# Counting and first layer of a two-layer graph network: which blocks of a chunk ScalarE copies out of PSUM and which VectorE casts

## The diff under test

The split of a chunk's seven source blocks is turned around. VectorE casts three blocks (0 to 2, `cnt3`) and ScalarE makes the fp32r copy of four (3 to 6, `cnt4`). The parts of a chunk were blocks 0-1, 2-3, 4-5 and 6; they are now 0-1, 2, 3-4 and 5-6. The one-hot operations are of three and then four blocks, the add behind count 1 is of four blocks, and the last add is of one. The semaphores are renamed; which events they count is the same.

```diff
@@ -964,10 +964,11 @@
         def first_layer(W, bias):
             cb = ExitStack()
             with cb:
-                NA, NO = G * G * 2 * P, (CH - G) * G * 2 * P
+                H = CH - G
+                NA, NO = H * G * 2 * P, (CH - H) * G * 2 * P
                 area = sb("b_area", [P, NA + NO + 2 * CH * GC], bf16, cb)
-                ohe = [area[:, 0:NA].rearrange("p (i w n) -> p i w n", w=2 * G, i=G),
-                       area[:, NA:NA + NO].rearrange("p (i w n) -> p i w n", w=2 * G, i=CH - G)]
+                ohe = [area[:, 0:NA].rearrange("p (i w n) -> p i w n", w=2 * G, i=H),
+                       area[:, NA:NA + NO].rearrange("p (i w n) -> p i w n", w=2 * G, i=CH - H)]
                 blk = [area[:, NA + NO + i * CH * GC:NA + NO + (i + 1) * CH * GC].rearrange(
                     "p (i n) -> p i n", n=GC) for i in range(2)]
                 gT = area[:, :].bitcast(f32)[:, 0:NBP * P]
@@ -981,11 +982,11 @@
                 pG = [ps(f"b_pG{i}", [P, GC], cb) for i in range(2)]
                 table_pe, table_act, table_dve, table_done = table_parts("t1", W, (*pG, *pO))
 
-                PART = ((0, 2), (2, 2), (4, 2), (6, 1))
+                PART = ((0, 2), (2, 1), (3, 2), (5, 2))
                 NPT = len(PART)
-                (b_ids, b_oh4, b_oh3, b_mm, b_ev, b_ex, b_cast, b_agg4, b_agg3, b_dma0, b_dma1,
+                (b_ids, b_ohc, b_ohx, b_mm, b_ev, b_ex, b_cast, b_aggc, b_aggx, b_dma0, b_dma1,
                  b_hs, b_own, b_sc, b_out, b_self) = (
-                    sem("b_" + n) for n in ("ids", "oh4", "oh3", "mm", "ev", "ex", "cast", "agg4", "agg3",
+                    sem("b_" + n) for n in ("ids", "ohc", "ohx", "mm", "ev", "ex", "cast", "aggc", "aggx",
                                             "dma0", "dma1", "hs", "own", "sc", "out", "self"))
                 b_dma = (b_dma0, b_dma1)
 
@@ -1016,7 +1017,7 @@
                                 .unsqueeze(3).to_broadcast([P, CH, nj * 2, 2])).then_inc(b_ids, 1)
 
                         def hot(g, c, p, nj, u, made):
-                            n, i0 = (G, CH - G)[u], u * G
+                            n, i0 = (H, CH - H)[u], u * H
                             k = (g * NCH + c) * NPT
                             wait(dve, b_mm, k - 2 if u == 0 else k)
                             if nj == G:
@@ -1040,8 +1041,8 @@
                         def cast(g, c, p, nj):
                             n = g * NCH + c
                             dve.wait_ge(b_ev, n * NPT + 2)
-                            wait(dve, b_agg4, n)
-                            nc.vector.tensor_copy(cnt4[:, :, 0:nj * P], blk[p][:, 0:G, 0:nj * P]).then_inc(b_cast, 1)
+                            wait(dve, b_aggc, n)
+                            nc.vector.tensor_copy(cnt3[:, :, 0:nj * P], blk[p][:, 0:H, 0:nj * P]).then_inc(b_cast, 1)
 
                         def scaled(g, q, nj):
                             wait(dve, b_own, g - 1)
@@ -1061,8 +1062,8 @@
                                 scale_sum(g - 1, 1 - q, G)
                             ids(g, c, p, nj)
                             dve.wait_ge(b_ids, g * NCH + c + 1)
-                            hot(g, c, p, nj, 0, b_oh4)
-                            hot(g, c, p, nj, 1, b_oh3)
+                            hot(g, c, p, nj, 0, b_ohc)
+                            hot(g, c, p, nj, 1, b_ohx)
                             if not first:
                                 cast(*before(g, c, nj)[:2], 1 - p, before(g, c, nj)[2])
                         with dve.If(flag > 0):
@@ -1126,26 +1127,26 @@
                         def count(g, c, t, nj):
                             n = g * NCH + c
                             i0, w = PART[t]
-                            u = i0 // G
-                            pe.wait_ge((b_oh4, b_oh3)[u], n + 1)
+                            u = i0 // H if i0 < H else 1
+                            pe.wait_ge((b_ohc, b_ohx)[u], n + 1)
                             wait(pe, b_ev, n * NPT + t - 1)
                             if t < 2:
                                 wait(pe, b_ex, n * 2 - 1 + t)
                             for i in range(w):
                                 for j in range(nj):
                                     last = nc.tensor.matmul(pA[t % 2][:, i, j * P:(j + 1) * P],
-                                                            ohe[u][:, i0 - u * G + i, 2 * j, :],
-                                                            ohe[u][:, i0 - u * G + i, 2 * j + 1, :],
+                                                            ohe[u][:, i0 - u * H + i, 2 * j, :],
+                                                            ohe[u][:, i0 - u * H + i, 2 * j + 1, :],
                                                             start=True, stop=True)
                             last.then_inc(b_mm, 1)
 
                         def add(g, q, c, nj, i0, i1):
-                            t = cnt4 if i0 < G else cnt3
+                            t, o = (cnt3, 0) if i0 < H else (cnt4, H)
                             for i in range(i0, i1):
                                 for part in range(2):
                                     last = nc.tensor.matmul(
-                                        pO[q][:, 0:nj * P], gr[:, c * CH + i, part, :], t[:, i % G, 0:nj * P],
-                                        start=c == 0 and i == G and part == 0, stop=False, skip_group_check=True)
+                                        pO[q][:, 0:nj * P], gr[:, c * CH + i, part, :], t[:, i - o, 0:nj * P],
+                                        start=c == 0 and i == H and part == 0, stop=False, skip_group_check=True)
                             return last
 
                         def chunk(g, q, c, p, nj, first):
@@ -1165,12 +1166,12 @@
                             if cb_ == 0:
                                 wait(pe, b_sc, gb - 1)
                             pe.wait_ge(b_ex, nb * 2 + 2)
-                            add(gb, qb, cb_, njb, G, CH).then_inc(b_agg3, 1)
+                            add(gb, qb, cb_, njb, H, CH).then_inc(b_aggx, 1)
                             count(g, c, 2, nj)
                             pe.wait_ge(b_cast, nb + 1)
                             add(gb, qb, cb_, njb, 0, 2)
                             count(g, c, 3, nj)
-                            add(gb, qb, cb_, njb, 2, G).then_inc(b_agg4, 1)
+                            add(gb, qb, cb_, njb, 2, H).then_inc(b_aggc, 1)
                             if c == 0:
                                 pe.wait_ge(b_hs, gb + 1)
                                 own(qb, njb, False).then_inc(b_own, 1)
@@ -1180,9 +1181,9 @@
                             each(pe, chunk)
                             nb = NG * NCH - 1
                             pe.wait_ge(b_ex, nb * 2 + 2)
-                            add(NG - 1, 0, NCH - 1, 1, G, CH).then_inc(b_agg3, 1)
+                            add(NG - 1, 0, NCH - 1, 1, H, CH).then_inc(b_aggx, 1)
                             pe.wait_ge(b_cast, nb + 1)
-                            add(NG - 1, 0, NCH - 1, 1, 0, G).then_inc(b_agg4, 1)
+                            add(NG - 1, 0, NCH - 1, 1, 0, H).then_inc(b_aggc, 1)
                             pe.wait_ge(b_hs, NG)
                             own(0, 1, False).then_inc(b_own, 1)
                         with pe.Else():
@@ -1207,10 +1208,10 @@
                                 act.wait_ge(b_mm, n * NPT + t + 1)
                                 nc.scalar.activation(blk[p][:, i0:i0 + w, 0:nj * P], pA[t % 2][:, 0:w, 0:nj * P],
                                                      ACT.Copy).then_inc(b_ev, 1)
-                                if i0 >= G:
-                                    if i0 == G:
-                                        wait(act, b_agg3, n)
-                                    nc.scalar.activation(cnt3[:, i0 - G:i0 - G + w, 0:nj * P],
+                                if i0 >= H:
+                                    if i0 == H:
+                                        wait(act, b_aggx, n)
+                                    nc.scalar.activation(cnt4[:, i0 - H:i0 - H + w, 0:nj * P],
                                                          pA[t % 2][:, 0:w, 0:nj * P], ACT.Copy).then_inc(b_ex, 1)
                             if c == 3 and not (isinstance(g, int) and g == 0):
                                 leave(g - 1, 1 - q, G)
```

## The computation

```python
# 6250 nodes, 200000 edges (sorted by dst), 128 features
edge_index = jnp.stack([src, dst])
h = jnp.maximum(_layernorm(x, axis=-1), 0.0)
x = x + _L0_gnn_ref(h, edge_index, W1, b1, W2, b2)
h = jnp.maximum(_layernorm(x, axis=-1), 0.0)
x = x + _L1_gnn_ref(h, edge_index, W_neigh, b_neigh, W_edge, b_edge, W_lin, b_lin)

def _L0_gnn_ref(x, edge_index, W1, b1, W2, b2):
    def gcn_conv(x, edge_index, W, b):
        ...
        norm = dinv[src] * dinv[dst]
        h = x @ W
        msg = h[src] * norm[:, None]
        out = jax.ops.segment_sum(msg, dst, num_segments=n)
        return out + b
    h = jax.nn.relu(gcn_conv(x, edge_index, W1, b1))
    h = jax.nn.relu(gcn_conv(h, edge_index, W2, b2))
    return h
```

## Baseline

| | |
|---|---|
| median of three runs | 2811.51 us |
| the profiled execution's own time | 2811.27 us |
| its span in the profile | 2809.4 us |
| TensorE matmul busy | 2610.0 us (93%) |
| VectorE busy | 2490.1 us (89%) |
| ScalarE busy | 1678.7 us (60%) |
| granted TensorE clock, mean | 0.969 |

### One profiled run, no edit

How to read it: one execution, slowest core, us unless ns; L and a number is a source line. 1 busy time by engine, 2 the same in 40 slices (tenths; PEclk the granted TensorE clock), 3 DMA queues, 4 the chain that set the end, 5 groups by cost and what they waited for, 6 DMA issues and landing times.

```text
span 2809.4 us, 79311 instructions
## 1 busy us (share of the span) xinstructions
PE 2610.0 (93%) x29886; PEld 2199.7 (78%) x29886; DVE 2490.1 (89%) x2866; ACT 1678.7 (60%) x3061; POOL 153.5 (5%) x416
## 2 busy tenths in 40 slices
PE   5778776999999989998899999999999999999998
PEld 4667665666666778886588888888888888888887
DVE  8999997999999867775799999999999999999997
ACT  1433333888888820002677777777777777777776
POOL 1000000000000000000001010010101001010101
PEclk9887998999999999999999999999999999999999
DMA  2000001333434368883244444444444444454442
GB/s 78 4 3 3 4 3 50 154 162 159 168 157 168 149 211 273 272 270 103 79 116 114 115 111 115 113 111 114 114 112 113 113 113 113 113 113 113 113 113 63
DMA packets 167918, 328.99 MB, mean 117 GB/s; under 512 B 35376, under 2 KB 133914, under 8 KB 167706
## 3 DMA queue, kind: packets, MB, share of 16 engines
q1 hardware_dynamic: 165962, 327.29, 40.1%
q10 hardware_dynamic: 1872, 0.59, 0.1%
HBM read 244.66 MB, written 83.16 MB: 117 GB/s over the span
## 4 chain that ended last, share of the span: by engine, by line
PE 50%; DVE 0%; DMA 0%; ACT 0%; POOL 0%; issue 0%; SPq 0%; POOLq 0%; DVEq 0%
PE pAg L1702 21%; PE pD L1686 14%; PE pD L1689 14%; PE pFin L1721 1%; PE pTr L1713 0%; DMA pick<-slot_rows 0%; DVE msg L1555 0%; DVE msg L1559 0%; ACT msg L1773 0%; DVE pick L1538 0%; POOLq L1460 0%; POOL e_base L1519 0%; POOL e_base L1512 0%; SPq L1463 0%; POOL e_ownp L1523 0%
## 5 line engine op out<-in xcount | busy, mean ns | idle before, releaser
L1686 PE MATMUL pD<-nega,pick 128*128 128x128 bf16 x7203 | 798.1, 220 | 8.2 <-DVE pick L1538 8.2
L1689 PE MATMUL pD<-gp,pick 128*128 128x128 bf16 x7203 | 795.6, 219 | 0.0
L1702 PE MATMUL pAg<-msg,put 128*128 128x512 f32 x2401 | 644.9, 408 | 1.4 <-DVE msg L1559 1.4
L1686 PEld LDWEIGHTS pD<-nega,pick 128*128 128x128 bf16 x7203 | 498.5, 98 | 77.7 <-issue 67.5
L1773 ACT ACTIVATE msg<-pD 128x896 fp32r<-128x896 f32 x343 | 316.1, 922 | 398.2 <-PE pD L1689 398.2
L1689 PEld LDWEIGHTS pD<-gp,pick 128*128 128x128 bf16 x7203 | 504.4, 98 | 0.0
L1702 PEld LDWEIGHTS pAg<-msg,put 128*128 128x128 f32 x2401 | 425.7, 189 | 80.4 <-issue 1.8
L1555 DVE TENSOR_TENSOR msg<-pD,msg 128x896 fp32r<-128x896 f32 x343 | 374.4, 1092 | 122.0 <-ACT msg L1773 122.0
L1546 DVE TENSOR_TENSOR put<-iotaF,slotA 128x896 fp32r<-128x896 f32 x343 | 371.2, 1082 | 0.0
L1559 DVE SCALAR_TENSOR_TENSOR msg<-pD,msg 128x896 fp32r<-128x896 f32 x343 | 370.4, 1080 | 0.0
L1208 ACT ACTIVATE b_area<-b_pA 128x1024 bf16<-128x1024 f32 (+1 forms) x364 | 310.8, 884 | 80.5 <-PE b_pA L1136 78.3
(11 more groups left out here) (212 smaller groups left out, 2462.4 us busy)
## 6 DMA issues: line engine op xcount, KB each, us to landing
pick<-slot_rows SPq DMA_DIRECT2D x686, 224.0 KB, 3.6
adj<-b_area SPq DMA_DIRECT2D x84, 896.0 KB, 3.5
g_ring<-adj SPq DMA_DIRECT2D x84, 512.0 KB, 4.4
g_ring<-adj SPq DMA_DIRECT2D x84, 384.0 KB, 4.0
dinvT<-scales SPq DMA_DIRECT2D x1, 3136.0 KB, 11.6
out<-e_res SPq DMA_DIRECT2D x48, 64.0 KB, 2.7
slot_rows<-rowS SPq DMA_DIRECT2D x98, 12.2 KB
adj<-b_area SPq DMA_DIRECT2D x7, 224.0 KB, 2.7
```

Source lines behind the costliest of these rows:

```text
L1686: nc.tensor.matmul(pD[p][:, k, :], pick[c][:, k * P:(k + 1) * P], nega[q][:, t, :], start=t == 0, stop=False)
L1689: last = nc.tensor.matmul(pD[p][:, k, :], pick[c][:, COLS + k * P:COLS + (k + 1) * P], gp[:, c * CH + k, t, :], start=False, stop=t == 2)
L1702: last = nc.tensor.matmul(pAg[q][:, :, :, :].rearrange("p t v d -> p (t v d)"), put[p][:, k, :], msg[p][:, k, :, :, :].rearrange("p t v d ...
```

## Timing with the edit

The kernel now needs 3.4% more time.

The changed kernel took 2906.64 us (median, 2905.16 to 2907.94) against 2811.65 us for the kernel before: a ratio of 1.0344, 95% interval 1.033 to 1.0358, so 95 us slower. The profiled execution has a span of 2904.3 us at a mean granted clock of 0.968.

The account below looks back on a forecast made before the run. A loop between TensorE and ScalarE was taken to set the counting stage's pace: about +1.07 us per chunk, 84 x 1.07 = 90 us, less some 3 us, gave 2898 us, slower by 3.1%, range 2880 to 2916.

Parts of the forecast that it names:

- The sum: Counting stage: 84 full-width chunks x 1.07 = 90 us more, less some 3 us for vanishing stalls behind VectorE.
- TensorE's part of the loop: Second count and accumulation in each chunk: about 0.2 us less for four fewer count matmuls, 0.46 more for two more accumulating ones.
- ScalarE's part: ScalarE behind the third count: two last instructions go from one block to two, eviction +0.43 us, last copy +0.40 us.
- The sum of the two: TensorE's and ScalarE's additions to the loop in the counting stage: together about +1.07 us in each chunk.
- The four terms: Per chunk on the loop: accumulation 0.46 us more, second count 0.2 less, eviction 0.43 more, last copy 0.40 more.
- The smaller second eviction: ScalarE's second eviction in each chunk, now one block: claimed not to help, as ScalarE then only idles longer.
- VectorE's relief: VectorE's cast in the counting stage: falls from 1.22 to about 0.96 us, but VectorE then waits, so it buys nothing.
- The strongest way to the other side: Counting stage: VectorE sets the pace, 84 x 0.26 us goes, 2790 us; chance of faster by over 0.2%: 4%.
- The 3 us for stalls behind VectorE that vanish: Full-width chunks of the counting stage: some 3 us of stalls behind VectorE vanish, taken off the 90 us.

## Review

### Why the prediction was right, and what it left out

The prediction was 2898 us, 3.1% slower, with a range of 2880 to 2916 us; the change measured 2906.64 us, 3.4% slower. Direction and mechanism held, and the size lies in the range. The sum came to 87 us and the two profiled spans differ by 94.9 us: the full-width chunks cost 3.7 us more than forecast, the narrow last group, which the sum left out, 6.16 us, what lies behind the stage 0.6 us, and the stage started 2.56 us earlier.

The main cause of the slowdown is a loop between TensorE and ScalarE, which the change lengthened at both ends. TensorE's second count of a chunk waits for ScalarE's last fp32r copy of the chunk before; the accumulation of the ScalarE-copied blocks and the third count follow in order; and ScalarE can't go on until the third count is done. Its period went from 5.62 to 6.72 us in the steady chunks, and the 84 full-width chunks took 565.82 us where they took 475.16: 90.66 of the 94.9 us between the two profiled spans. What shows that it is this loop, and not ScalarE's greater load: with every engine's work left as it was and TensorE's order alone changed, so that four of the eight accumulating matmuls come behind the third count (and those of the VectorE-cast blocks behind the fourth), the kernel took 2825.15 us instead of 2906.64. And the same one-block ScalarE copy, added to each chunk, left the full-width chunks as they were (565.17 us) in ScalarE's wait for the third count, and made them 65.3 us longer behind it, 40 us of that by the copy's own length.

Point by point:

- **TensorE's part of the loop, forecast at about +0.26 us a chunk (0.46 more for two more accumulating matmuls, 0.2 less for four fewer counting matmuls).** From ScalarE's first eviction to its eviction of the third count it was 2.84 us (904.92 to 907.76) and is 3.09 us (900.51 to 903.60), so +0.25 us. The smaller second count was sized by giving it its eight matmuls back: +0.228 us a chunk in the full-width stretch.
- **ScalarE's part, forecast at +0.83 us.** From the eviction of the third count to the next chunk's first eviction it was 2.78 us (902.14 to 904.92) and is 3.63 us (903.60 to 907.23), +0.85 us. Each instruction with a second block comes 0.42 to 0.44 us later than one with one block. The Trainium skill's page "ScalarE: Activation LUTs", section "What ACT_TABLE_LOAD costs", gives one element per cycle and lane at 1.2 GHz; for 512 elements more that is, as an estimate from that page, 0.43 us. By that rate, the trace agrees.
- **The sum of the two, given as +1.07 us a chunk.** The four terms as they are printed (0.46 - 0.2 + 0.43 + 0.40) make 1.09 us, and the period grew by 1.10 us. Over 84 chunks the slip is 1.7 us.
- **The smaller second eviction buys nothing, since ScalarE only waits longer.** That held: its wait before the third count's eviction grew from 0.87 to 1.54 us.
- **VectorE's relief buys nothing.** That held too. The cast fell from 1.22 to 0.95 us, as forecast, and VectorE went from 97.05 to 78.45 us busy of 100. With the lighter cast alone in the kernel before (three blocks in place of four, ScalarE's copies as they were, a part of the aggregation left out), the time was 0.9999 of what it was (0.9989 to 1.0009). The page "Perfetto Trace Analysis" of the Trainium skill, section "Identifying the Most-Contended Engine", says to optimise the engine with the highest occupancy first. Here that was VectorE at 97 of 100, and the measurement decides otherwise: relieving it alone was worth nothing. The same page's "Optimization Strategy" has one look, on the engine that one optimises, for the gaps and the semaphore that ends each. VectorE had hardly a gap; done on ScalarE, it leads to the wait of 0.87 us for the third count.
- **The strongest way to the other side, VectorE setting the pace, 2790 us.** The same run rules it out: 2808.84 us without ScalarE's additional copies.
- **What the sum left out: the narrow last group.** The prediction multiplied by the 84 full-width chunks and gave the seven narrow ones nothing. They took 6.16 us more (28.84 against 22.68 us). The granted clock was 0.50 in them from 1071 to 1084 us, while it was 1.00 from 974 to 982 us in the kernel before and 0.85 from 982 to 990; there eight narrow accumulating matmuls took 1.95 us, and 1.09 us at full clock. The lower clock is not all of the 6.16 us: a narrow chunk took 2.25 to 2.37 us before, 2.66 us after while the clock was still full, and 4.14 us at the lower clock. Nor is all of it sure to be the change's: the kernel before with the lighter cast took 24.70 us for that group, at a granted clock of 0.58 from 982 to 990 us. The shares were not separated. With the accumulation split the clock stayed at 1.00 in that group and it took 21.84 us.
- **The 3 us for stalls behind VectorE that vanish.** Some 2 us did vanish: per chunk the full-width stretch grew by 90.66 / 84 = 1.08 us, where the loop alone grew by 1.10 us, and the casts, which came at uneven steps of mostly 5.42 to 6.04 us before, came at even steps of 6.72 us after. That VectorE was behind them is not shown. With the lighter cast alone the full-width stretch stayed at 476.37 us against 475.16, so relieving VectorE gave nothing of it back.

The 2.56 us by which the stage started earlier have no cause in the change that was found; two kernels that execute the same up to the stage started it at 491.81 and 488.21 us, so as much comes and goes by itself. The 0.6 us behind the stage were not looked into.

### What to carry to other kernels

When three engines are each near full, the busiest one is not necessarily the one that sets the pace: follow one period of the timeline and ask which wait closes a loop, then add up what lies on that loop, in instructions of both engines. Moving work from one engine to another costs twice if it lands on the loop at both ends (here one more block per chunk in ScalarE's copies and two more matmuls ahead of the count that ScalarE waits for), and a copy of one block put in the loop's wait was free. Before sizes are rebalanced, look at the order: moving four accumulating matmuls behind the third count, and the remaining ones behind the fourth, gave back 81 of the 95 us.

### What the runs showed of the hardware

TensorE's clock fell here again and again although no single idle time in the chunk reached 2 us. With 1.30 us of idleness ahead of the second count in each 6.72 us chunk the granted clock was 1.00 from 600 to 700 us, and so it was with 1.52 us in a chunk of 6.96 us. With one more one-block ScalarE copy on the loop it was 1.79 us per 7.20 us chunk, and the clock fell to 0.50 (1.2 of 2.4 GHz) for about 3 us in roughly one chunk in five. Such a chunk took about 8.7 us; eight accumulating matmuls took 3.29 instead of 2.11 us. Over the stage that was about 25 us that the loop alone did not account for. The length of one idle time does not settle it: in the narrow last group of the changed kernel the clock fell to 0.50 near 1071 us behind idle times of 0.31 and 0.70 us. The Trainium skill's page "TensorE: Matmul & The Clock Gate", section "A second HAM failure mode: psum-queue depth-cycling", tells of a kernel in which short, frequent idle times between groups of matmuls make the clock go up and down between its two levels. The traces agree in this: the clock went up and down between 1.00 and 0.50 with the 1.79 us above, and not with 1.30 or 1.52 us. What decides which chunk is hit was not tested.
